# GQA output product in fp32 without a split, MHA maxima in two parts, MHA outputs one pair later, all engine orders set anew

**Trace summary.** The page is one execution under the profiler, slowest core; times in us unless marked ns, Lnnn a source line. Parts: engine busy times, 40 slices in busy tenths (PEclk is TensorE's granted clock), DMA queues, the critical chain, the costliest instruction groups (busy, mean ns, idle before and its releaser), DMA issues.

```text
span 2010.3 us, 76315 instructions
## 1 busy us (share of the span) xinstructions
PE 1886.1 (94%) x28784; PEld 1570.3 (78%) x28784; DVE 1672.3 (83%) x3516; ACT 1443.4 (72%) x2603; POOL 1497.9 (75%) x1830
## 2 busy tenths in 40 slices
PE   5699999999899998999999999999989999999995
PEld 5578887788788887888778887888878788888874
DVE  7588888898788887888788888889878888898873
ACT  3377777777677776777677777777767777777762
POOL 2478777787687876788777887778767787788862
PEclk7599999999999999999999999999999999999997
DMA  4278888989889899898888888888887888787884
GB/s 157 55 141 161 160 160 159 166 159 159 150 162 163 156 166 148 164 165 155 161 152 167 159 156 154 171 162 159 157 151 161 161 159 159 154 162 162 162 149 102
DMA packets 1164823, 310.79 MB, mean 155 GB/s; under 512 B 1139254, under 2 KB 1163132, under 8 KB 1164412
## 3 DMA queue, kind: packets, MB, share of 16 engines
q1 hardware_dynamic: 1164412, 305.43, 81.1%
HBM read 15.93 MB, written 4.19 MB: 10 GB/s over the span
## 4 chain that ended last, share of the span: by engine, by line
PE 63%; DMA 11%; POOL 9%; issue 6%; SPq 4%; DVE 4%; ACT 2%; POOLq 0%; ACTq 0%; DVEq 0%
PE ring L1129 35%; DMA arena<-arena 10%; PE sc L1262 6%; PE o_ps L1129 6%; PE ring L1331 4%; PE o_ps L1280 3%; POOL arena L589 3%; PE sc L1245 2%; PE sc L1260 2%; POOL p_sm L566 2%; DMA arena<-p_sm 2%; SPq L443 2%; POOL v_packed L584 1%; POOL p_sg L561 1%; PE ring L1200 1%
## 5 line engine op out<-in xcount | busy, mean ns | idle before, releaser
L561 POOL TENSOR_TENSOR p_sg<-arena,p_sg 128x512 f16<-128x512 f32 (+1 forms) x256 | 347.5, 1357 | 205.9 <-ACT p_sg L626 205.9
L1129 PE MATMUL ring<-ctx_two,m_w 128*128 128x154 f16 x6144 | 442.8, 232 | 2.2 <-DVE o_tg L818 2.2
L1129 PEld LDWEIGHTS ring<-ctx_two,m_w 128*128 128x128 f16 x6144 | 426.2, 98 | 3.2 <-DVE o_tg L818 3.1
L1001 DVE TENSOR_TENSOR arena<-sc,row_max 128x616 f32<-128x616 f32 (+2 forms) x512 | 405.7, 793 | 17.4
L566 POOL TENSOR_TENSOR p_sm<-arena,p_sm 128x616 f16<-128x616 f32 x256 | 337.6, 1319 | 99.7 <-ACT p_sm L626 99.7
L1129 PE MATMUL ring<-wv_m,ctx_two 128*77 128x512 f16 x1536 | 363.1, 381 | 1.0 <-DVE q_mix L822 1.0
L626 ACT ACTIVATE arena<-ring 128x462 f16<-128x462 f32 (+1 forms) x384 | 196.6, 512 | 141.7 <-PE ring L1129 141.7
L589 POOL TENSOR_TENSOR arena<-arena 128x1024 f16<-128x1024 f32 x128 | 272.9, 2132 | 29.1 <-ACT arena L626 25.4
L1129 PEld LDWEIGHTS ring<-wv_m,ctx_two 128*77 128x77 f16 x1536 | 165.2, 116 | 149.1 <-DVE q_mix L822 46.6
L1262 PE MATMUL sc<-arena,x_s 128*128 128x512 f16 (+1 forms) x1152 | 263.4, 337 | 0.0
L720 ACT ACTIVATE arena<-arena,log_w,rstd 128x512 f32<-128x512 f32 (+1 forms) x256 | 227.4, 888 | 9.2 <-DVE arena L1001 9.2
(11 more groups left out here) (160 smaller groups left out, 3611.6 us busy)
## 6 DMA issues: line engine op xcount, KB each, us to landing
ctx_nat<-in_ctx_dram SPq DMA_DIRECT2D x64, 77.0 KB
x_nat<-in_x_dram SPq DMA_DIRECT2D x64, 64.0 KB, 2.9
arena<-p_sg SPq DMA_TRANSPOSE x256, 3.3
arena<-p_sm SPq DMA_TRANSPOSE x256, 3.9
out_dram<-y_out SPq DMA_DIRECT2D x64, 64.0 KB, 2.2
arena<-in_L_xattn_Wk_dram SPq DMA_DIRECT2D x2, 1024.0 KB, 6.0
arena<-in_L_xattn_Wv_dram SPq DMA_DIRECT2D x2, 1024.0 KB, 6.5
arena<-arena SPq DMA_TRANSPOSE x128, 4.7
```

The costliest lines, as they stand in the source:

```text
L561: pool.tensor_tensor(p_sg[k][:, LO, 0:e - a], probs_flat[:, a:e], p_sg[k][:, HI, 0:e - a], ALU.subtract).then_inc(sems["pg_lo"], 1)
L1001: dve.tensor_tensor(shifted[:, hs, :], s_view[:, hs, :], row_max[:, hs].unsqueeze(2).to_broadcast([P, hs.stop - hs.start, S]), ALU.subtrac ...
L1129: ins = pe.matmul(out, a, b, start=(n == 0), stop=(n == len(passes) - 1))
```

**Starting point.**

- median of 3 runs: 2015.4 us (2012.62 to 2023.83)
- profiled execution, own time: 2012.08 us
- its span in the trace: 2010.3 us
- TensorE (PE) busy: 1886.1 us, 94%
- VectorE (DVE) busy: 1672.3 us, 83%
- GpSimd (POOL) busy: 1497.9 us, 75%
- ScalarE (ACT) busy: 1443.4 us, 72%
- granted TensorE clock, whole span: 0.973
- fp32 product of 128x128 by 128x128 (L1328): 0.38 us
- three score products of 512 columns (L1262), from their start to the start of what follows: 0.64 us (1008.28 to 1008.92)

**Reference program.**

```python
# layers 0 and 2: 16 heads of 8, 4 key/value heads
xn = rmsnorm(x, norm_w)
q = (xn @ wq).reshape(B, T, 16, 8); k = cond @ wk; v = cond @ wv
attn = softmax(einsum('btgrd,bsgd->bgrts', qg, k) * 8 ** -0.5)
x = x + einsum('bgrts,bsgd->btgrd', attn, v).reshape(B, T, 128) @ wo
# layers 1 and 3: 16 heads of 64
logits = einsum('bhqd,bhkd->bhqk', x @ Wq, ctx @ Wk) * 64 ** -0.5 + col_bias
out = einsum('bhqk,bhkd->bhqd', softmax(logits), ctx @ Wv)
x = out.reshape(B, T, 1024) @ Wo + bo + x
```

**Change tried.**

- The GQA output product takes `wo_g` and the turned output `o_tg` in fp32 in one product; the low parts of both and `low_turned` on VectorE go.
- `maximum_m` has two parts in place of three; the first waits for two score parts.
- `output_m`, `turn_out`, `finish_m`, `last_layer` and `store` of an MHA item come one pair later in program order (m - 6 in place of m - 4, `turn_out` m - 4 in place of m - 2).
- The order of the steps in a pair is another on each engine, and with it the order of the ring's uses.

```diff
@@ -95,7 +95,7 @@
     assert NG == 6 and len(V_CHUNKS) == 2
 
     G_NEEDED = [1 + max(n for n, (h0, h1) in enumerate(G_CHUNKS) if h0 * S < min(HS, (k + 1) * BANK)) for k in range(3)]
-    MAX_PARTS = list(zip((0, BANK // S, 2 * BANK // S), (BANK // S, 2 * BANK // S, H)))
+    MAX_PARTS = [(0, 2 * BANK // S), (2 * BANK // S, H)]
 
 
     g_each, m_each, g_first, m_last = (1, 0, 1, 0), (0, 1, 0, 1), (1, 0, 0, 0), (0, 0, 0, 1)
@@ -113,10 +113,10 @@
         "pg_exp": times(2, g_each), "pg_hi": times(2, g_each), "pg_lo": times(2, g_each),
         "turned_g0": times(16, g_each), "turned_g1": times(16, g_each),
         "og_raw": g_each, "og_rcp": g_each, "og_norm": g_each,
-        "ot_raw": g_each, "ot_hi": g_each, "ot_lo": g_each, "yg_raw": g_each,
+        "ot_raw": g_each, "ot_copy": g_each, "yg_raw": g_each,
         "g_raw": times(NG, m_each), "g_hi": times(NG, m_each), "g_lo": times(NG, m_each),
         "xm_f32": m_each, "xm_hi": m_each, "xm_lo": m_each, "xb": m_each,
-        "sm_raw": times(3, m_each), "sm_max": times(3, m_each), "sm_sub": times(2, m_each),
+        "sm_raw": times(3, m_each), "sm_max": times(2, m_each), "sm_sub": times(2, m_each),
         "pm_exp": times(2, m_each), "pm_hi": times(2, m_each), "pm_lo": times(2, m_each),
         "turned_m0": times(16, m_each), "turned_m1": times(16, m_each),
         "v_raw": times(2, m_each), "v_hi": times(2, m_each), "v_lo": times(2, m_each),
@@ -174,8 +174,9 @@
 
         g, m = 2 * n, 2 * n + 1
         lead, chunks = fold_work(n)
-        uses = [("g", lead, k) for k in chunks] + [("yg", g - 4, 0), ("ct", g + 4, 0), ("ym", m - 4, 0), ("kv", g + 2, 0)]
-        return uses + [("vp", g, 0), ("q", g + 2, 0), ("ot", g - 2, 0), ("v", m, 0), ("v", m, 1)]
+        return [("g", lead, chunks[0]), ("ym", m - 6, 0), ("g", lead, chunks[1]), ("ct", g + 4, 0), ("g", lead, chunks[2]),
+                ("yg", g - 4, 0), ("vp", g, 0), ("kv", g + 2, 0), ("ot", g - 2, 0), ("q", g + 2, 0),
+                ("v", m, 0), ("v", m, 1)]
 
     RING = 3
     RING_START = [sum(len(ring_uses(i)) for i in range(n)) for n in range(PAIRS + 1)]
@@ -211,7 +212,7 @@
             return name, at(name, it, following(j), 1)
         if kind == "ot" and not exists(it, j):
             return "om_norm", at("om_norm", it, j + 1, 2)
-        name = {"g": "g_lo", "kv": "kv_lo", "ct": "ct_lo", "vp": "vp_copy", "q": "q_mix", "v": "v_lo", "ot": "ot_lo"}[kind]
+        name = {"g": "g_lo", "kv": "kv_lo", "ct": "ct_lo", "vp": "vp_copy", "q": "q_mix", "v": "v_lo", "ot": "ot_copy"}[kind]
         return name, at(name, it, j, k + 1)
 
     with ExitStack() as ctx:
...
@@ -471,18 +472,17 @@
 
             def pair(it, n):
                 g, m = 2 * n, 2 * n + 1
+                if exists(it, m - 4):
+                    turn_out(it, m - 4)
                 if exists(it, g):
                     turn_g(it, g, 0)
                     turn_g(it, g, 1)
+                if layer(g + 4) == 0 and exists(it, g + 4) and exists(it + 1, g + 4):
+                    load(it, g + 4)
+                if layer(m - 6) == LAYERS - 1 and exists(it, m - 6):
+                    store(it, m - 6)
                 if exists(it, m):
                     turn_m(it, m, 0)
-                if layer(m - 4) == LAYERS - 1 and exists(it, m - 4):
-                    store(it, m - 4)
-                if layer(g + 4) == 0 and exists(it, g + 4) and exists(it + 1, g + 4):
-                    load(it, g + 4)
-                if exists(it, m - 2):
-                    turn_out(it, m - 2)
-                if exists(it, m):
                     turn_m(it, m, 1)
 
             for n in range(-3, PAIRS):
@@ -597,15 +597,16 @@
                 if exists(it, g):
                     low_part(it, g, 0)
                     low_part(it, g, 1)
+                if exists(it, m + 2):
+                    x_parts(it, m + 2)
+                if exists(it, g):
                     pack_values(it, g)
+                if exists(it, g + 2):
+                    spread_keys(it, g + 2)
                 if exists(it, m):
                     low_part(it, m, 0)
-                if exists(it, g + 2):
-                    spread_keys(it, g + 2)
                 if exists(it, m - 2):
                     low_out(it, m - 2)
-                if exists(it, m + 2):
-                    x_parts(it, m + 2)
                 if exists(it, m):
                     low_part(it, m, 1)
 
...
@@ -748,14 +749,14 @@
                     act.wait_ge(sems["turned_o"], at("turned_o", it, m - 2, 16))
                 high(o_s[:, HI, :], o_n, 1.0).then_inc(sems["o_hi"], 1)
 
-            def high_turned(it, n, g):
+            def turned(it, n, g):
                 b = ring_bank(n, ("ot", g, 0))
                 act.wait_ge(sems["ot_raw"], at("ot_raw", it, g, 1))
                 if exists(it, g + 1):
                     act.wait_ge(sems["om_norm"], at("om_norm", it, g + 1, 2))
                 if exists(it, g - 2):
                     act.wait_ge(sems["yg_raw"], at("yg_raw", it, g - 2, 1))
-                high(o_tg[:, HI, :], ring[:, b, 0:T], 1.0).then_inc(sems["ot_hi"], 1)
+                high(o_tg[:, :], ring[:, b, 0:T], 1.0).then_inc(sems["ot_copy"], 1)
 
             def last_layer(it, n, m):
                 st, b = stream(m), ring_bank(n, ("ym", m, 0))
@@ -768,34 +769,34 @@
                 lead, chunks = fold_work(n)
                 if exists(it, lead):
                     folded(it, n, lead, chunks[0])
+                if layer(m - 6) == LAYERS - 1 and exists(it, m - 6):
+                    last_layer(it, n, m - 6)
+                if exists(it, lead):
                     folded(it, n, lead, chunks[1])
-                    folded(it, n, lead, chunks[2])
-                if exists(it, g):
-                    exponential_g(it, g, 0)
-                    high_g(it, g, 0)
-                    exponential_g(it, g, 1)
                 if layer(g + 4) == 0 and exists(it, g + 4):
                     turn_context(it, n, g + 4)
                 if exists(it, g):
+                    exponential_g(it, g, 0)
+                if exists(it, lead):
+                    folded(it, n, lead, chunks[2])
+                if exists(it, g):
+                    high_g(it, g, 0)
+                    exponential_g(it, g, 1)
                     high_g(it, g, 1)
+                    picked_values(it, n, g)
                 if exists(it, g + 2):
                     keys_values(it, n, g + 2)
-                if exists(it, g):
-                    picked_values(it, n, g)
-                if layer(m - 4) == LAYERS - 1 and exists(it, m - 4):
-                    last_layer(it, n, m - 4)
                 if exists(it, m):
                     exponential_m(it, m, 0)
                     high_m(it, m, 0)
                 if exists(it, g + 2):
                     queries(it, n, g + 2)
+                if exists(it, g - 2):
+                    turned(it, n, g - 2)
                 if exists(it, m - 2):
                     high_out(it, m - 2)
                 if exists(it, m):
                     values(it, n, m, 0)
-                if exists(it, g - 2):
-                    high_turned(it, n, g - 2)
-                if exists(it, m):
                     values(it, n, m, 1)
                     exponential_m(it, m, 1)
                     high_m(it, m, 1)
...
@@ -994,7 +994,7 @@
 
             def maximum_m(it, m, k):
                 h0, h1 = MAX_PARTS[k]
-                dve.wait_ge(sems["sm_raw"], at("sm_raw", it, m, k + 1))
+                dve.wait_ge(sems["sm_raw"], at("sm_raw", it, m, k + 2))
                 dve.tensor_reduce(row_max[:, h0:h1], s_view[:, h0:h1, :], AX_X, ALU.max).then_inc(sems["sm_max"], 1)
 
             def shift(hs, done):
@@ -1014,7 +1014,7 @@
                 shift(G_SUB[k], sems["sg_sub"])
 
             def shift_m(it, m, k):
-                dve.wait_ge(sems["sm_max"], at("sm_max", it, m, k + 2))
+                dve.wait_ge(sems["sm_max"], at("sm_max", it, m, k + 1))
                 shifted_free(it, m, k)
                 shift(slice(k * HALF, (k + 1) * HALF), sems["sm_sub"])
 
@@ -1045,11 +1045,6 @@
                 dve.wait_ge(sems["om_rcp"], at("om_rcp", it, m, k + 1))
                 dve.tensor_tensor(dst, o[:, :, :, 0:MD], r.to_broadcast([P, nb, nh, MD]), ALU.mult).then_inc(sems["om_norm"], 1)
 
-            def low_turned(it, n, g):
-                b = ring_bank(n, ("ot", g, 0))
-                dve.wait_ge(sems["ot_hi"], at("ot_hi", it, g, 1))
-                low(o_tg[:, LO, :], ring[:, b, 0:T], 1.0, o_tg[:, HI, :]).then_inc(sems["ot_lo"], 1)
-
             def finish_g(it, n, g):
 
                 st, b = stream(g), ring_bank(n, ("yg", g, 0))
@@ -1072,41 +1067,39 @@
                     maximum_g(it, g)
                 if exists(it, lead):
                     folded(it, n, lead, chunks[0])
+                if layer(m - 6) != LAYERS - 1 and exists(it, m - 6):
+                    finish_m(it, n, m - 6)
                 if exists(it, g):
```

(56 more changed lines are left out.)

**Forecast.** TensorE, busy for 94% of the span, was taken to bound the kernel, so only its own stalls and work counted: 2015 - 33 - 24 + 6 + 26 = 1990 us, between 1965 and 2014.

**Outcome.** Change in run time: -1.5%.

The changed kernel takes 1984.55 us (median of 4 runs, 1984.03 to 1986.99), against 2014.01 us for the kernel before beside it: ratio 0.9845, 95% interval 0.9817 to 0.9873.

What follows compares the result with a forecast made beforehand.

Steps and rivals of the forecast that it cites:

- The wait of the output product goes: MHA output product on TensorE: its wait for the transposing DMA, 33 us between 100 and 1900 us, should vanish.
- The new bank order takes away the second context-value wait: Second context-value chunk on TensorE: its 0.19 us wait per pair for the queries' bank, freed by q_mix, goes: 24 us.
- The fp32 product costs 0.05 us a pair: GQA output product on TensorE: fp32 takes about 0.05 us more than three fp16 passes, adding 6 us.
- q_mix behind the last maximum and shift on VectorE: q_mix ends at 1031.70, not 1030.56; TensorE's GQA scores stall about 0.2 us in each pair, adding 26 us.
- Dropping the VectorE half of the split: With the merged maximum it frees about 0.3 us of VectorE, 83% busy; worth nothing by itself.
- The way to a slower kernel: VectorE reaches the MHA normalisation 0.4 us late, q_mix too; stall 0.6 us, 2041 us; chance of slower 0.11.

**Why the forecast of 1990 us came close, and which of its steps failed.**

The main cause of the 29 us is the MHA output product, which no longer waits for the DMA that transposes its operands. The MHA scores and GQA values, the last of which stood right ahead of this wait and are counted with it, went from 3.31 to 2.90 us in a mean steady pair; small new waits took part of that back, and the whole pair went from 14.62 to 14.36 us. But the move alone doesn't bring it: with the outputs one pair later and all else as before, the kernel took 2090 us, and with all the rest of the change but the outputs early, 2056 us. No run shows a gain of the new orders alone (those 2056 us) or of the fp32 product alone (2015.9 us). Together they keep VectorE and ScalarE from setting the pace, so that a quiet pair takes 14.11 us, against 14.94 with the later outputs alone and 13.93 before.

**The wait of the output product goes: right in mechanism, small in size.** The forecast took the 33 us of idle time named by the DMA and no more. Summed over the pairs, 46 us went. Some idle time ahead of the same product bears no name, and the idle time shown is less than the delay. In the old kernel:

```profile
PE ring L1328 <- issue: 4.1, 6, 1.0
```
```profile
1022.76 0.81 PE L1262 MATMUL sc<-arena,x_s 128*128 128x512 f16 x3
...
1024.09 0.48 PE L1328 MATMUL ring<-ident_y,x_b 128*128 128x128 f32 x2 [0.51 <-DMA arena<-arena]
```

The product starts 1.33 us behind the start of the scores, where 0.64 is the distance without a wait: 0.69 us late, with 0.51 shown as idle.

**The new bank order takes away the second context-value wait, 24 us: failed.** The forecast saw that q_mix no longer frees that bank, and did not ask what frees it instead. It is ScalarE's copy of the turned output. In the steady pair of the new kernel it began at 1030.91, when ScalarE's copy of the queries, q_hi, ended, and the MHA normalisation that it also needs had ended only at 1030.83. So the bank comes no earlier: 55.7 us of waiting weight loads against 45.5, and the context values went from 2.67 to 2.76 us. The size was off besides, as the one pair that the forecast read took 2.75 us and the mean steady pair 2.67.

**The fp32 product costs 0.05 us a pair: right.** 0.221 us from start to start against 0.167 for three fp16 passes, the same two figures with the product alone in the old kernel and with the split put back in the new one; alone in the old kernel it lengthened quiet pairs from 13.93 to 13.98 us and left the whole time where it was (ratio 1.0003, 0.999 to 1.0016). The Trainium skill, in "FP8 and Floating Point Precision", section "TensorE Precision Notes", has true fp32 go through the array in 4 passes; the trace agrees, 0.221 to 0.167 being as 4 to 3.

**q_mix behind the last maximum and shift on VectorE is a cost of 26 us: failed in its sign.** The stall it leaves is 0.05 us a pair, 7 us. With this order undone in the changed kernel, the time rose to 2023.5 us, 39 us more. The forecast laid VectorE's three steps end to end from where q_mix started in the old kernel, 1029.82. In the new one q_mix could not start before ScalarE's copy q_hi ended, at 1030.92. The maximum, from 1030.75 on, and the shift, which ended at 1031.97, used this time, and the next GQA scores, which overwrite the banks that the shift reads, came 0.37 us sooner than with the order undone.

**Dropping the VectorE half of the split, which the fp32 product makes needless, is worth nothing: failed.** In the old kernel no gain of it was seen. In the changed one, putting the split back took 2056 us, 72 us more: the 0.29 us step, and 0.39 us of waiting for ScalarE ahead of it, stand in the path to both the second context values and q_mix. That VectorE is busy 83% of the time does not say what a step in a loop is worth.

**The sum.** 33 + 24 - 6 - 26 = 25 us was forecast. Summed over all pairs from the fourth on, the same terms are 46 - 10 - 7 - 7 = 22 us. The MHA values give 5 more, longer idling where the program loop turns takes 4, and smaller terms give 2: 25 us. The first three pairs take 1.4 and the end gives 5.1, which with the rounding makes the 28.4 us between the spans. That the total came close is luck: the term of the context values gave 34 us too much, and those of q_mix and of the output product 19 and 13 too little.

**The way to a slower kernel** was a VectorE that reaches the MHA normalisation late, with q_mix late behind it. With the move of the outputs alone q_mix was late indeed (quiet pairs 14.94 us against 13.93), but the delay began with ScalarE, which waited 1.94 us for a fold chunk behind the moved product. The change avoids it, in part by the two pieces that the forecast priced as costs: undoing q_mix's place cost 39 us, and undoing the fp32 product 72.

Open: with the later outputs, the fp32 product, the turned output ahead of the queries and VectorE's order put into the old kernel, it took 2040 us, 55 above the changed one. What is left (the third score part and the picked values ahead of the keys on TensorE, the first exponential ahead of the third fold copy on ScalarE, GpSimd's and SyncE's orders, the two-part maximum) was not taken apart. In that kernel TensorE's queries waited for the keys' bank (72.9 us), which points to the first of these, and is only argued.

**What to carry to other kernels.**

When engines run fixed orders in a repeating pattern, removing the longest wait can lengthen the period, as it did here from 13.93 to 14.94 us: look for the loop from one iteration's product to the same product of the next, over all engines, and add up what stands in it, idle gaps included. When a bank or buffer gets a new predecessor, ask when that one becomes free, and not only that the old one is gone. A step put ahead of one that waits for another engine can be nearly free, and behind it be paid for: 1.2 us of VectorE work left a stall of 0.05 us a pair in the one place and lengthened the pair by another 0.37 in the other.

**What the runs showed of the hardware.**

Where the program loop turns, TensorE idles some 3 us in every kernel (the longest 2.8 to 4.8). It then runs the next few microseconds at the lower of its two clock levels. After 3.38 us of idling, the first fold chunk took 2.52 us; a chunk of the same size a few microseconds on, 1.37. The changed kernel's TensorE:

```profile
986.78 0.38 PE L1230 MATMUL sc<-ones,x_sq 128*128 128x1 f32 x2 [3.38 <-issue]
987.01 1.16 PE L1238 MATMUL sc<-k_bd,q_mix 128*128 128x308 f16 x6
987.97 2.52 PE L1122 MATMUL ring<-ctx_two,m_w 128*128 128x154 f16 x18
...
991.99 1.37 PE L1122 MATMUL ring<-ctx_two,m_w 128*128 128x154 f16 x18
```

The granted clock was 1.00 through the idle time, 0.50 from 987.2 to 990, which is the lower level, 1.2 GHz, and 1.00 again, 2.4 GHz, from 991 on. The old kernel's granted clock was 0.50 from 1001 to 1004, after 2.92 us of idling, and with the outputs one pair later alone it was 0.50 from 1041 to 1044, after 2.78. In the changed kernel the two pairs about each turn took 34.6 to 36.3 us together, where two such pairs without it take 29.2. The Trainium skill, in "Runtime: NRT & Kernel Launch", section "Instruction fetch mechanics", says that a taken branch whose target is outside the fetched window stalls execution until it is fetched. The idle time at the turn, 3.38 us here, fits that; no run here shows what fills it.
